# Cross attention: VectorE sums three of twelve weight tiles, and one step serves both halves' 36-key tile

**Profile.** One profiled execution on the slowest core, in us unless ns is written; L12 is line 12 of the kernel. 1 busy time (PEld: TensorE's weight loads), 2 busy tenths in 40 slices (PEclk: granted clock), 3 DMA queues, 4 the chain that ended last, 5 costly groups with the idle time before them and its releaser, 6 DMA issues. The chain is left out here.

```text
span 2775.5 us, 44043 instructions
## 1 busy us (share of the span) xinstructions
PE 2338.4 (84%) x15814; PEld 1245.8 (45%) x15814; DVE 1698.0 (61%) x2455; ACT 1174.7 (42%) x2466; POOL 1394.3 (50%) x774
## 2 busy tenths in 40 slices
PE   2787999995998989799997698899799996662778
PEld 2454444453554556244443454555244443331445
DVE  5656666643666767766661665867766651559665
ACT  2345454552443433254543343433345452332343
POOL 4340899992000544399997000554499995033320
PEclk9977999996999989799998799989799998785789
DMA  2012000001121011000000121011000000201011
GB/s 68 16 48 60 1 2 1 1 2 42 59 62 52 1 56 54 1 1 2 1 1 1 56 62 37 15 56 41 1 1 1 1 1 17 65 17 22 15 35 46
DMA packets 70412, 71.06 MB, mean 26 GB/s; under 512 B 34134, under 2 KB 51634, under 8 KB 69782
## 3 DMA queue, kind: packets, MB, share of 16 engines
q1 hardware_dynamic: 70238, 68.73, 8.5%
HBM read 65.86 MB, written 2.69 MB: 25 GB/s over the span
## 5 line engine op out<-in xcount | busy, mean ns | idle before, releaser
L1136 POOL TENSOR_TENSOR L_xattn_total_w<-L_xattn_total_w,L_xattn_pr 128x800 f32<-128x800 f32 x432 | 813.4, 1883 | 64.5 <-ACT L_xattn_pr L1259 2.5
L1259 ACT ACTIVATE L_xattn_pr<-banks 128x400 f32<-128x400 f32 x1056 | 475.1, 501 | 453.6 <-PE banks L1185 428.0
L1287 DVE TENSOR_REDUCE L_xattn_top<-banks 128x4 f32<-128x1928 f32 x210 | 442.2, 2106 | 331.4 <-PE banks L1149 331.4
L1196 PE MATMUL banks<-L_xattn_pr,kv_tok 128*64 128x400 f32 x2112 | 444.7, 500 | 0.1
L1185 PE MATMUL banks<-L_xattn_q_hh,kv_hl 128*64 128x400 f16 x2304 | 396.0, 340 | 0.0
L1185 PE MATMUL banks<-L_xattn_q_l,kv_h 128*64 128x400 f16 x2304 | 389.9, 334 | 0.0
L401 POOL MEMSET L_attn_v<- 100x4096 f32 x3 | 10.6, 3517 | 495.3 <-POOLq L120 495.3
L1185 PEld LDWEIGHTS banks<-L_xattn_q_hh,kv_hl 128*64 128x64 f16 x2304 | 128.5, 107 | 264.3 <-ACT L_xattn_pr L1259 162.0
L1310 DVE RECIPROCAL banks<-banks 128x100 f32<-128x100 f32 x192 | 134.4, 749 | 130.4 <-PE banks L1209 130.4
L1543 PE MATMUL banks<-L_ffn_src_h,L_ffn_gu_h 128*128 128x400 f16 x584 | 197.6, 338 | 14.6 <-DVE L_ffn_src_l L1692 14.4
L1543 PE MATMUL banks<-L_ffn_src_l,L_ffn_gu_h 128*128 128x400 f16 x584 | 197.7, 339 | 0.0
(11 more groups left out here) (265 smaller groups left out, 4350.2 us busy)
## 6 DMA issues: line engine op xcount, KB each, us to landing
L_ffn_gu<-in_L_ffn_gu SPq DMA_DIRECT2D x73, 256.0 KB, 2.6
L_xattn_raw<-in_L_xattn_raw SPq DMA_DIRECT2D x32, 384.0 KB, 2.9
L_ffn_dn<-in_L_ffn_dn SPq DMA_DIRECT2D x65, 128.0 KB, 2.0
L_xattn_raw<-in_L_xattn_raw SPq DMA_DIRECT2D x16, 288.0 KB, 2.7
L_xattn_rkr<-in_L_xattn_rkr SPq DMA_DIRECT2D x48, 64.0 KB, 2.9
ctx_raw<-in_ctx SPq DMA_DIRECT2D x8, 352.0 KB
L_xattn_kct<-in_L_xattn_kct SPq DMA_DIRECT2D x16, 96.0 KB, 2.7
L_attn_wo<-in_L_attn_wo SPq DMA_DIRECT2D x4, 256.0 KB, 3.8
```

What stands on the lines that cost most here:

```text
L1136: ins = pool.tensor_tensor(to, to, weights_of(u), ALU.add)
L1196: ins = pe.matmul(k.banks[DL * c:DL * (c + 1), PV, 0:NT], k.kv_tok[:, b, t, :], weights[:, c * NT:(c + 1) * NT], start=t == 0, stop=t == L ...
L1259: act.activation(weights_of(u)[0:m, c * NT:(c + 1) * NT], k.banks[0:m, c, 0:NT], ACT.Exp)\
L1287: dve.tensor_reduce(top3[:, 4 * p:4 * p + n], k.banks[:, TOPS:TOPS + n, 0:TOP], X, ALU.max)\
```

**Starting point.**

- median of 3 executions: 2774.45 us (2768.88 to 2775.24)
- the profiled execution's own time: 2777.92 us
- its span in the profile: 2775.5 us
- granted TensorE clock, mean over the span: 0.903 of full speed
- TensorE matmul (PE), busy: 2338.4 us, 84%
- VectorE (DVE), busy: 1698.0 us, 61%
- GpSimd (POOL), busy: 1394.3 us, 50%
- ScalarE (ACT), busy: 1174.7 us, 42%

**Reference program.**

```python
def _L0_xattn_ref(hidden_q, kv_c, Wq, w_kc_q, w_kc_kv, W_qr, W_kr, Wo):
    q_hk = (hidden_q @ Wq.T).reshape(b, s, H, K)
    q_big = jnp.einsum('bshk,hkq->bshq', q_hk, w_kc_q)
    sin, cos = _rope_tables(l, D_C, kv_c.dtype)
    kv_rope = kv_c * cos[None] + _rotate_half(kv_c) * sin[None]
    q_r = jnp.einsum('bshq,hqr->bhsr', q_big, W_qr)
    k_r = jnp.einsum('bld,hdr->bhlr', kv_rope, W_kr)
    scores = jnp.einsum('bhsr,bhlr->bhsl', q_r, k_r)
    attn = jax.nn.softmax(scores, axis=-1)
    ctx_c = jnp.einsum('bhsl,bld->bhsd', attn, kv_rope)
    ctx_lat = jnp.einsum('bhsd,hkd->bshk', ctx_c, w_kc_kv)
    out = ctx_lat.reshape(b, s, H * K) @ Wo.T
    return out
```

**Change tried.** VectorE takes three tiles of each half (5, 6, 7 of the first, 4, 5, 6 of the second) and sums them in one reduction for each 400 columns into a new buffer `part`, in steps 9 and 11 for the first half, 16 and 18 for the second. GpSimd makes nine adds a half, one of them that of `part`. The 36-key tile has its scores and exponentials made once a batch, in step 11: the first half of the queries on partitions 0 to 63, the second on 64 to 127, from new copies of these keys padded to 64; the weighing still takes place in both halves. The turn of the maxima moves from step 17 to 18, the output from 9 to 11, the total of the first half from 15 to 16. At a stage's end the inversions, the normalization and the projection go in four pieces of 100 columns, and the first half of the last projection comes before the last total.

```diff
@@ -545,6 +545,8 @@
                 pool.memset(k.kv_h1[0:DL, :], 0.0).then_inc(blanked, 1)
                 pool.wait_ge(blanked, 1)
                 pool.memset(k.kv_h1[0:2, :], 1.0).then_inc(blanked, 1)
+                for last in (k.last_hl, k.last_h1, k.last_tok):
+                    pool.memset(last[:, :, :], 0.0).then_inc(blanked, 1)
 
             @block.vector
             def _(dve):
@@ -581,6 +583,13 @@
                 with dve.Fori(0, B // CTX_SLOTS - 1) as i:
                     slots(i, False)
                 slots(B // CTX_SLOTS - 1, True)
+
+                dve.wait_ge(blanked, 5)
+                dve.wait_ge(low, B)
+                for last, keys in ((k.last_hl, k.kv_hl), (k.last_h1, k.kv_h1)):
+                    dve.tensor_copy(last[:, :, 0:L_LAST],
+                                    keys[:, 0:B * L].rearrange("p (b l) -> p b l", l=L)[:, :, (LT - 1) * P:L])
+                dve.tensor_copy(k.last_tok[DL:2 * DL, :, :], k.kv_tok[0:DL, :, LT - 1, :])
 
             @block.scalar
             def _(act):
@@ -1054,14 +1063,17 @@
 QT = (Q + P - 1) // P
 STEPS = 2 * LT
 SLOTS = 8
-ADDS = LT - 1
+SUMMED = ((5, 6, 7), (4, 5, 6))
+LAST, PART = LT - 1, LT
+GATHERED = ((1, 2, 3, 4, 8, PART, 9, 10, LAST), (1, 2, 3, LAST, 7, PART, 8, 9, 10))
+ADDS = len(GATHERED[0])
 CHUNKS = 4
 TOP_TILES = QT * len(TOP_AT)
 QUADS = (TOP_TILES + 3) // 4
 EARLY = 2
 TOPS_STEPS = {1: (1, 2), 3: (1, 3), 5: (1, 4), 7: (1, 5), 9: (1, 6), 11: (1, 7), 13: (1, 8), 15: (1, 9), 21: (2, 0), 23: (2, 1)}
-TURN, OUTPUT = 17, 9
-SUM_OF_LAST, SUM_OF_FIRST = 3, 15
+TURN, OUTPUT = 18, 11
+SUM_OF_LAST, SUM_OF_FIRST = 3, 16
 PV, SUMS, TOPS = 2, 3, 4
 
 
@@ -1081,22 +1093,32 @@
         pr = sb("pr", [P, SLOTS, 2 * NT])
         pr_last = sb("pr_last", [P, 2 * NT])
         total_w = sb("total_w", [P, 2, 2 * NT])
+        part = sb("part", [P, 2, 2 * NT])
         raw = sb("att_raw", [P, 2, NT])
         att = sb("att", [P, 2, NT])
         top3 = sb("top3", [P, QT * len(TOP_AT)])
         top = sb("top", [P, QT])
         shift = sb("shift", [QT, 2, P], F16)
         sem = k.sems("cross", (
-            "scored", "exped", "weighted", "gathered", "summed", "raw", "recip", "normed",
+            "scored", "exped", "weighted", "gathered", "parted", "summed", "raw", "recip", "normed",
             "tops", "tops_used", "topped", "turned", "shift_high", "shifted", "shift_in", "out", "added", "cleared"))
 
         def weights_of(u):
             s = u % STEPS
             return pr[:, s % SLOTS, :] if s % LT < LT - 1 else pr_last[:, :]
 
-        def gathered_after(u):
-
-            return ADDS * (u // LT) + min(max(u % LT, 1), ADDS)
+        def scored_before(u):
+
+            return 2 * (u - u // STEPS)
+
+        def exped_after(u):
+
+            u = u - LT if u % STEPS == STEPS - 1 else u
+            return scored_before(u) + 2
+
+        def add_of(v, t):
+
+            return ADDS * v + GATHERED[v % 2].index(max(t, 1)) + 1
 
         def queries(q, b, half, c):
 
@@ -1125,16 +1147,25 @@
             def _(pool):
                 def gather(v, n):
 
-                    u, to = LT * v + n + 1, total_w[:, v % 2, :]
-                    pool.wait_ge(sem["exped"], 2 * u + 2)
-                    if n == 0:
+                    t, to, sums = GATHERED[v % 2][n], total_w[:, v % 2, :], sem["gathered"]
+                    if n >= 1:
+                        pool.wait_ge(sums, ADDS * v + n)
+                    if t == PART:
+                        pool.wait_ge(sem["parted"], 2 * v + 2)
+                        pool.tensor_tensor(to, to, part[:, v % 2, :], ALU.add).then_inc(sums, 1)
+                    elif t == LAST:
+                        pool.wait_ge(sem["exped"], exped_after(LT * v + t))
+                        rows = slice(DL * (v % 2), DL * (v % 2) + L_LAST)
+                        pool.tensor_tensor(total_w[rows, v % 2, :], total_w[rows, v % 2, :], pr_last[rows, :], ALU.add)\
+                            .then_inc(sums, 1)
+                    elif n == 0:
+                        pool.wait_ge(sem["exped"], exped_after(LT * v + t))
                         if v >= 2:
                             pool.wait_ge(sem["summed"], v - 1)
-                        ins = pool.tensor_tensor(to, weights_of(u - 1), weights_of(u), ALU.add)
+                        pool.tensor_tensor(to, weights_of(LT * v), weights_of(LT * v + t), ALU.add).then_inc(sums, 1)
                     else:
-                        pool.wait_ge(sem["gathered"], ADDS * v + n)
-                        ins = pool.tensor_tensor(to, to, weights_of(u), ALU.add)
-                    ins.then_inc(sem["gathered"], 1)
+                        pool.wait_ge(sem["exped"], exped_after(LT * v + t))
+                        pool.tensor_tensor(to, to, weights_of(LT * v + t), ALU.add).then_inc(sums, 1)
 
                 for v in range(2 * B):
                     for n in range(ADDS):
@@ -1174,26 +1205,32 @@
                 def scores(u):
 
                     b, s = u // STEPS, u % STEPS
-                    half, at = s // LT, b * L + s % LT * P
+                    half, at, before = s // LT, b * L + s % LT * P, scored_before(u)
                     if s == 0:
                         pe.wait_ge(sem["shift_in"], 32 * b + 32)
                     for c in range(2):
                         if u >= 1:
-                            pe.wait_ge(sem["exped"], 2 * (u - 1) + c + 1)
-                        for n, (keys, q) in enumerate(((k.kv_hl, k.q_hh), (k.kv_h1, k.q_l))):
-                            for o in range(0, P, DL):
-                                ins = pe.matmul(k.banks[o:o + DL, c, 0:NT], keys[:, at + o:at + o + DL],
-                                                queries(q, b, half, c), start=n == 0, stop=n == 1)
+                            pe.wait_ge(sem["exped"], before + c - 1)
+                        if s == LAST:
+                            pairs, of_half = ((k.last_hl[:, b, :], k.q_hh), (k.last_h1[:, b, :], k.q_l)), (0, 1)
+                        else:
+                            pairs, of_half = ((k.kv_hl, k.q_hh), (k.kv_h1, k.q_l)), (half, half)
+                        for n, (keys, q) in enumerate(pairs):
+                            for o in range(2):
+                                w = keys if s == LAST else keys[:, at + DL * o:at + DL * (o + 1)]
+                                ins = pe.matmul(k.banks[DL * o:DL * (o + 1), c, 0:NT], w, queries(q, b, of_half[o], c),
+                                                start=n == 0, stop=n == 1)
                         ins.then_inc(sem["scored"], 1)
 
                 def weigh(u):
                     b, t = u // STEPS, u % LT
                     weights = weights_of(u)
-                    pe.wait_ge(sem["exped"], 2 * u + 2)
+                    values = k.last_tok[:, b, :] if u % STEPS == STEPS - 1 else k.kv_tok[:, b, t, :]
+                    pe.wait_ge(sem["exped"], exped_after(u))
                     if t == 0 and u >= LT:
                         pe.wait_ge(sem["raw"], u // LT)
                     for c in range(2):
-                        ins = pe.matmul(k.banks[DL * c:DL * (c + 1), PV, 0:NT], k.kv_tok[:, b, t, :],
+                        ins = pe.matmul(k.banks[DL * c:DL * (c + 1), PV, 0:NT], values,
                                         weights[:, c * NT:(c + 1) * NT], start=t == 0, stop=t == LT - 1)
                     ins.then_inc(sem["weighted"], 1)
 
@@ -1210,13 +1247,17 @@
                                         total_w[:, u % 2, c * NT:(c + 1) * NT], start=True, stop=True)
                     ins.then_inc(sem["summed"], 1)
 
-                def output(b):
-
-                    pe.wait_ge(sem["normed"], 2 * b + 2)
-                    for n in range(PAIRS):
-                        ins = pe.matmul(k.banks[0:S, SUMS, 0:D], att[:, n // 4, (n % 4) * S:(n % 4 + 1) * S],
+                def output(b, half):
+
+                    for n in range(PAIRS // 2 * half, PAIRS // 2 * (half + 1)):
+                        if b == B - 1 and half:
+                            pe.wait_ge(sem["normed"], 2 * b + 1 + n % CHUNKS + 1)
+                        elif n % CHUNKS == 0:
+                            pe.wait_ge(sem["normed"], 2 * b + (2 if b < B - 1 else 1))
+                        ins = pe.matmul(k.banks[0:S, SUMS if b < B - 1 else TOPS, 0:D], att[:, n // 4, (n % 4) * S:(n % 4 + 1) * S],
                                         k.wvo[:, n, :], start=n == 0, stop=n == PAIRS - 1)
-                    ins.then_inc(sem["out"], 1)
+                    if half:
+                        ins.then_inc(sem["out"], 1)
 
                 for t in range(QT):
                     first_tops(t)
@@ -1227,21 +1268,23 @@
                 for b in range(B):
                     for s in range(STEPS):
                         u = STEPS * b + s
-                        if u + 1 < STEPS * B:
+                        if u + 1 < STEPS * B and s != STEPS - 2:
                             scores(u + 1)
```

(68 more changed lines are left out.)

**After the run.** The edit cost 1.6% of the run time.

The changed kernel takes 2817.51 us (2815.35 to 2818.58) where the kernel before takes 2774.84 us: 42.7 us or 1.6% more, ratio 1.0157 with a 95% interval of 1.0140 to 1.0175. The forecast was 2812 us.

A forecast was written before the change was run, and what follows sets the result against it. The prediction took TensorE and GpSimd both to pace the stage, GpSimd by a hair. A gain of 66 us, a loss of 102 and 2 for setup made +38 us on the kernel before: 2812 us, range 2755 to 2850.

The forecast's parts named there:

- The wait of 3.0 us a batch: Step 13: TensorE stands still about 3.0 us because ScalarE needs VectorE's second partial sum before overwriting tile 5.
- The knock-on: Steps 16 and 3: GpSimd's four adds behind the late sum end late for the totals, about 0.7 and 1.15 us.
- the sum of 4.85 us: Loss per batch from the late second partial sum, wait and late totals together, in seven batches of three stages.
- The gain of 66 us: Three stages, about 22 us each: the end cut from 23 to about 10 us, some 9 us from the loop.
- the loss: Seven batches in three stages lose 4.85 us each through the late second partial sum, 102 us.
- TensorE's need of 43.5 us a batch: Loop: the joint tile drops one score step a batch, so TensorE needs about 43.5 us, GpSimd 36.
- The end of a stage: From last weighing to last add: fewer adds and an end in pieces cut 23 us to about 10.
- 9 were forecast: Loop of each stage: some 9 us gained, beside the shorter end.
- the setup: Setup of the changed kernel: adds 2 us.

**Why the forecast was right, and where its terms were not.**

The forecast was that the change frees GpSimd and shortens each stage's end, worth 66 us, and loses more, 102 us, because VectorE's second partial sum comes too late for ScalarE: 2812 us. The kernel measured 2817.5 us against 2774.8 us.

**The main cause.** In step 11 VectorE, which works in order, first reduces a quad of maxima, which TensorE mostly issues behind its 3.70 us output, and only then makes the second partial sum of tiles 5 to 7. ScalarE may not overwrite tile 5 in step 13 before that sum, and TensorE has no bank for the next scores before ScalarE. TensorE stood idle 21 times, 59.6 us in all, about 2.8 us each. This is shown by order alone: with the sum moved ahead of the quad, the same instructions took 2722.0 us, 95.5 us less than the change, and the idle time fell to 2.8 us. With both sums behind the quad the pauses were 1.41 us longer, 89.2 us in all, and the kernel took 2854.7 us. With the output put back to step 9 it took 2828.0 us, and the first batch of each stage, which has no output, pauses too (2.99 us), so the output's new place is not the cause; and that VectorE has more work is not either, as the faster order has the same work.

**The wait of 3.0 us a batch** was right to 0.2 us (2.81 in the batch traced, 2.84 on average). How the 3.0 us were put together was not written out; the one part that was, the second sum, was estimated at 1.35 us and took 1.52.

**The knock-on was the wrong one.** The forecast added 1.85 us a batch, 39 us in 21, because GpSimd's last adds would reach the totals of steps 16 and 3 late. In the batch traced there is no such wait. In the whole run TensorE waited 12.8 us for GpSimd before a total, 9.8 of them at the stages' ends, so at most 3.0 us are left for it. In its place TensorE ran slowly. It had been idle for 2.81 us, and its matmuls then started 0.34 instead of 0.17 us apart for 3.6 us, at 1.2 instead of 2.4 GHz; the granted clock of 6.6 us around the pause was 0.74, and that of the batch with the sum moved ahead 1.00. From step 12's weighing to step 14's passed 7.96 us with the late sum and 3.33 us with the early one, 4.63 us more. One of the 21 pauses, as long as this one (2.81 us), was followed by a granted clock of 1.00, and there the same two steps took 6.40 us: the pause alone cost 3.07 us, and the slower clock the other 1.56 of the 4.63. Over the 21 batches these steps took 164.4 us with the late sum and 73.5 with the early one, 90.9 of the 95.5 us. The step that failed was to take the price of a wait as its idle time, and to put GpSimd's lateness beside it. That the sum of 4.85 us came out near 4.63 was luck: 1.85 us for a wait that was not there stood in for 1.56 us of slower clock that was not foreseen.

The Trainium skill's page "TensorE: Matmul & The Clock Gate" (Part 1, "What's actually happening") says that the throttled clock is the default and that activity releases it. The trace agrees in so far as the lower clock followed 20 of the 21 pauses; that it did not follow the other is not explained by any run here.

**The gain of 66 us** was too high. With the sum moved ahead of the quad, which takes the loss away, the gain is 2774.1 - 2722.0 = 52 us. TensorE's need of 43.5 us a batch held (43.51 us). The end of a stage, forecast to fall from 23 to 10 us, took 12.4 us in the third stage: GpSimd was still 3.28 us late, and the last total took 1.60 us, as before the change. From the first weighing of the first stage to the end of its last one 344.4 us became 337.9 us with the early sum, 6.5 us less in a stage where 9 were forecast. The 2 us forecast for the setup are measured apart in no run. That 2812 us came within 6 us of the measured time is thus luck in part: the gain, less the setup, was put 12 us too high and the loss 6.5 us too high, and the two errors work against each other.

**Where the gain came from** was not seen either. The change also lets a GpSimd add wait for its own predecessor first and for the exponentials second. That order alone, in the kernel before, cut the step from one add to the next from 2.02 to 1.96 us, and the time to 2758.9 us (ratio 0.9948, 0.9931 to 0.9966). GpSimd had paced the stage: before, TensorE waited for it at 13 totals, ten of them inside the stages, 42.2 us in all; with the waits turned, only at the three ends, 29.4 us. With the joint tile and the end in pieces, but eleven adds on GpSimd, the kernel took 2735.9 us. VectorE's sums, which the change is named for, bring the last 14 us when well placed (2735.9 to 2722.0) and cost 82 us as placed (2735.9 to 2817.5). The 14 us come from the stages' ends alone, where TensorE's wait for GpSimd fell from 9.2 to 3.3 us in the first stage; that stage's tile steps took 335.9 us without the sums and 337.9 us with them placed early. Once the waits were turned and the joint tile was in, GpSimd with eleven adds no longer held TensorE up between the ends, so there was nothing there for the sums to free.

**What to carry to other kernels.**

When work moves to an engine with free time, look at what stands ahead of it in that engine's order and who needs the result by when: VectorE had 16 us a batch to spare (28.2 of 44.2 us busy), and 1.5 us of work in the wrong place cost 4.6 us a batch. Follow the chain from the late result through every buffer that it frees to the engine that paces, and price a pause of TensorE by the time to the next undisturbed step, not by the idle time alone. Where an engine paces a stage by many like instructions, look at the step between their starts: 0.06 us in each of 528 adds, some 30 us of GpSimd's time, was worth 15 us here. And measure again who paces after each part of a change: with the waits turned and the joint tile in, GpSimd was no longer short of time inside the stages.

**What the runs showed of the hardware that was not expected.**

- A pause of TensorE of 2.81 us was followed by 3.6 us of matmuls at half speed, in the middle of a stage whose clock is otherwise 1.00. Not every pause was: the clock fell behind 20 of the change's 21 pauses (2.81 to 2.99 us), behind 14 of 21 with the output in step 9 (2.99 to 3.00 us), and behind all 21 with both sums late (4.25 us). What decides it is not shown.
- GpSimd's 128x800 add took 1.88 us in all kernels, but the step to the next one was 2.02 us with the exponentials' wait written first and 1.96 us with the wait for the add before written first.
- An add of 36 partitions took GpSimd as long (1.88 us, in the changed kernel) as one of 128.
- VectorE's sum of three tiles, 1,200 elements read in strides, took 1.43 to 1.54 us; the maximum of 1,928 elements in PSUM took 2.17 us. By element the strided one is slower, 1.2 to 1.3 against 1.13 ns.
